# A two-layer transformer kernel: bias by a TensorE product, ScalarE drains of Q, K and V, and another order of the beginning

**Profiler page.** How to read it: one execution, slowest core, us unless ns; L and a number is a source line. 1 busy time by engine, 2 the same in 40 slices (tenths; PEclk the granted TensorE clock), 3 DMA queues, 4 the chain that set the end, 5 groups by cost and what they waited for, 6 DMA issues and landing times.

```text
span 225.9 us, 4025 instructions; the slowest of 8 cores (223.4 to 225.9 us)
## 1 busy us (share of the span) xinstructions
PE 212.6 (94%) x1374; PEld 153.8 (68%) x1374; DVE 159.5 (71%) x482; ACT 140.8 (62%) x299; POOL 71.2 (32%) x88
## 2 busy tenths in 40 slices
PE   6499989999999999999999999999999999798993
PEld 5379767876667556567669659998875665454881
DVE  1298976999979899599544645777889996234551
ACT  2462687678747586796936791397396869475140
POOL 3914618209062200266341612253220007111020
PEclk9799999999999999999999999999999999999998
DMA  5897003000500020023161000000000000100011
GB/s 128 245 225 230 3 3 96 3 1 1 192 6 3 0 74 0 0 73 99 44 176 37 25 0 3 0 0 4 1 1 6 0 1 0 51 0 1 3 44 49
DMA packets 7252, 10.32 MB, mean 46 GB/s; under 512 B 2144, under 2 KB 3760, under 8 KB 7232
## 3 DMA queue, kind: packets, MB, share of 16 engines
q1 hardware_dynamic: 7232, 10.06, 15.5%
HBM read 8.91 MB, written 0.52 MB: 42 GB/s over the span
## 4 chain that ended last, share of the span: by engine, by line
PE 77%; DVE 7%; DMA 6%; ACT 4%; SPq 2%; issue 2%; POOL 0%; DVEq 0%; ACTq 0%
PE scores L896 12%; PE ctx_ps L915 11%; PE work L795 10%; PE work L865 9%; PE work L812 9%; PE work L818 8%; PE work L814 8%; PE scores L901 4%; DMA probs<-in_w 4%; DVE work L1110 3%; DMA QT<-minus_max 2%; PE work L997 1%; ACT QT L609 1%; PE work L998 1%; SPq L444 1%
## 5 line engine op out<-in xcount | busy, mean ns | idle before, releaser
L687 ACT ACTIVATE probs<-scores 128x512 f32<-128x512 f32 (+1 forms) x128 | 66.2, 571 | 24.1 <-PE scores L896 12.7
L896 PE MATMUL scores<-QT,KT 128*128 128x512 f32 (+1 forms) x128 | 46.2, 428 | 1.2 <-DMA QT<-minus_max 1.2
L865 PE MATMUL work<-KT,QT 128*128 128x384 f32 (+11 forms) x144 | 42.2, 380 | 0.9 <-ACT KT L666 0.6
L1110 DVE CUSTOM_DVE_ANT_0 work<-work,seen_sb 128x288 f32<-128x288 f32 (+7 forms) x64 | 34.7, 609 | 2.9 <-PE work L865 2.7
L865 PEld LDWEIGHTS work<-KT,QT 128*128 128x128 f32 x144 | 25.5, 190 | 8.4 <-DVE rowmax L1110 2.0
L915 PE MATMUL ctx_ps<-probs,V 128*32 128x512 f32 (+1 forms) x256 | 29.9, 573 | 0.0
L525 POOL TENSOR_TENSOR rstd<-veps,neghalf 128x1 f32<-128x1 f32 x14 | 7.8, 558 | 65.7 <-DVE veps L1035 65.7
L896 PEld LDWEIGHTS scores<-QT,KT 128*128 128x128 f32 x128 | 23.5, 190 | 7.0 <-DMA QT<-minus_max 2.1
L544 POOL TENSOR_TENSOR rot<-qk,sin_sb 128x160 f32<-128x160 f32 (+1 forms) x24 | 13.8, 593 | 32.4 <-DVE qk L1056 23.3
L1114 DVE TENSOR_REDUCE rowmax<-work 128x2 f32<-128x128 f32 (+7 forms) x48 | 20.0, 464 | 2.8 <-PE work L874 2.6
L812 PE MATMUL work<-w_hi,xT_hi 128*128 128x384 f32 (+1 forms) x64 | 20.3, 334 | 0.7 <-DVE w_lo L1197 0.3
(11 more groups left out here) (124 smaller groups left out, 436.7 us busy)
## 6 DMA issues: line engine op xcount, KB each, us to landing
stage<-in_w SPq DMA_DIRECT2D x6, 384.0 KB, 3.5
stage<-in_wd SPq DMA_DIRECT2D x4, 512.0 KB, 4.3
stage<-in_wf SPq DMA_DIRECT2D x2, 536.0 KB, 5.6
x_sb<-in_x SPq DMA_DIRECT2D x4, 256.0 KB, 5.8
probs<-in_w SPq DMA_DIRECT2D x2, 384.0 KB, 9.0
x_own<-x_sb SPq DMA_DIRECT2D x4, 128.0 KB, 2.7
out_x<-x_own SPq DMA_DIRECT2D x2, 256.0 KB, 2.1
b_sb<-in_b SPq DMA_DIRECT2D x1, 384.0 KB, 8.5
```

What stands on the lines that cost most here:

```text
L687: nc.scalar.activation(probs[:, s % RING, lo:hi], scores[:, s % SCORE_BANKS, lo:hi], ACT.Exp).then_inc(exp_done, 1)
L865: ins = nc.tensor.matmul(bank(unit)[:, 0:len(gs) * keys], QT[:, n % QRING, q, j * P:(j + 1) * P], KT[:, layer, gs[0]:gs[-1] + 1, 0:keys], ...
L896: ins = nc.tensor.matmul(scores[:, s % SCORE_BANKS, lo:hi], KT[:, layer, g, i * P:(i + 1) * P], QT[:, n % QRING, g // 2, lo:hi], start=Tru ...
L1110: drained(nc.vector.tensor_tensor_reduce(bank(unit)[:, 0:keys], bank(unit)[:, 0:keys], seen[:, BANK - keys:BANK], 1.0, MASKED, ALU.add, AL ...
```

**Old kernel.**

| what | value |
|---|---|
| time, median of three runs | 228.49 us (227.62 to 229.18) |
| time of the profiled execution | 227.69 us, span of its slowest core 225.9 us |
| spans of the eight cores | 223.4 to 225.9 us |
| TensorE (PE) busy | 212.6 us, 94% of the span |
| VectorE (DVE) busy | 159.5 us, 71% |
| ScalarE (ACT) busy | 140.8 us, 62% |
| GpSimd (POOL) busy | 71.2 us, 32% |
| PE busy, tenths in 40 slices of 5.6 us | 6499989999999999999999999999999999798993 |
| DMA share, tenths in the same slices | 5897003000500020023161000000000000100011 |

**Task.**

```python
qkv = jnp.einsum('bsh,oh->bso', hidden_states, w_qkv) + b_qkv
qkv = qkv.reshape(B, S, N_KV, Q_PER_KV + 2, HEAD_DIM)
q, k, v = ...                      # 32 query heads, 8 key and value heads of 16
q = _rope(q, cos, sin)             # x * cos + rotate_half(x) * sin
k = _rope(k, cos, sin)
probs = softmax(where(mask, q @ k * SM_SCALE, min))
out = (probs @ v) @ w_dense.T + b_dense
...
x = x + attn_a(layernorm(x))
x = x + ffn(layernorm(x))          # with mixed @ B_w.T * SCALING, the LoRA product
x = x + attn_b(layernorm(x))
x = x + ffn(layernorm(x))
```

**Change tried.** The bias is loaded to two partitions, rows 0 and 32, of a tile that is otherwise zero; ScalarE rounds both, and VectorE turns the second into the rounding rest. A product of ones with this tile opens each of the eight first-layer QKV products and adds the bias in PSUM. ScalarE now drains values, queries and keys of the first layer; VectorE's cosine product reads the PSUM bank. The LoRA matrices are loaded ahead of the second weight chunk, and the LoRA product stands behind the transposition of the first tile. The zero products go from 10 and 8 to 14 and 3, and those ahead of the first maxima are gone. All five order strings change; their beginnings are shown.

```diff
-WARM_START, WARM_SECOND, WARM_MAXIMA = 10, 8, 2
+WARM_START, WARM_SECOND = 14, 3
+BIAS_ROWS = (0, QB)
...
     "tensor": spelled("tensor",
-        "ccddddgwhhhghihhhgicjjjdhjhjjhcdghjjhhkihdgjjhkhhjjjhijhjgmmjjhhkknnjjj..."
+        "cwcdddgdghhhhhihhhgcijjdjhjhhcdgjhjjhhkihdgjjhkhhjjjhjigmmjhjhjnkkhjhjn..."
     "vector": spelled("vector",
-        "ababIIccIIddeafedfdehhhebhhfhhhabcdhhehfcdhhhlfehfd..."
+        "abIcabIIIdecdfedafbeadbhhhhhfhhhecdhhhcfdehhhheffdl..."
     "scalar": spelled("scalar",
-        "IbIbccIIffgfgifwbgcijjIbjjcjgfIijfjjgjjjjijjgjjjnnjj..."
+        "bIcIbIIcddfdfgdgfibgcbwijdjjjcfdgIIijjjffdjjgjjjjjig..."
...
-        b1_sb = sb("b1_sb", [P, QKV])
+        b1_rows = sb("b1_rows", [P, QKV], F32R)
+        ones_sb = sb("ones_sb", [P, P], F32R)
...
+        b1_sb = probs[:, 2:4, :].rearrange("p a c -> p (a c)")[:, 0:QKV]
...
             tile(0)
+            for row in BIAS_ROWS:
+                sp.dma_start(b1_sb[row:row + 1, :], b1.partition_broadcast(1)).then_inc(b1_loaded, 16)
             sp.dma_start(ident_sb[:], ident).then_inc(ident_loaded, 16)
             chunk(0)
+            sp.dma_start(cores_sb, cores_t).then_inc(lora_loaded, 16)
+            sp.dma_start(bw_sb, bw_t).then_inc(lora_loaded, 16)
             chunk(1)
             tile(1)
-            sp.dma_start(b1_sb[:], b1.partition_broadcast(P)).then_inc(b1_loaded, 16)
...
-            sp.dma_start(cores_sb, cores_t).then_inc(lora_loaded, 16)
-            sp.dma_start(bw_sb, bw_t).then_inc(lora_loaded, 16)
...
+            act.wait_ge(b1_loaded, 16 * len(BIAS_ROWS))
+            act.wait_ge(rows_cleared, 1)
+            for row in BIAS_ROWS:
+                nc.scalar.activation(b1_rows[row:row + 1, :], b1_sb[row:row + 1, :], ACT.Copy).then_inc(bias_hi, 1)
...
+                elif kind == "QKV" and not own_tile(at[0]):
+                    n, hf = at
+                    if half_index(n, hf) == 0:
+                        act.wait_ge(values_set, 1)
+                    wait_filled(act, work_filled, step)
+                    nc.scalar.activation(V[:, 0, n, GH * hf:GH * (hf + 1), 0:HD],
+                                         bank(step)[:, QKH:QKH + KH].rearrange("p (g d) -> p g d", d=HD), ACT.Copy)
+                    if half_index(n, hf) >= 2:
+                        act.wait_ge(sin_ready, half_index(n, hf) - 1)
+                    nc.scalar.activation(qk[:, half_index(n, hf) % 2, :], bank(step)[:, 0:QKH], ACT.Copy).then_inc(qk_ready, 1)
...
+                dst = bank(unit)[:, 0:width]
+                if biased:
+                    if unit == FIRST_PRODUCTS[0]:
+                        pe.wait_ge(bias_ready, 2)
+                    nc.tensor.matmul(dst, ones_sb[:], b1_rows[:, first:first + width], start=True, stop=False)
...
-                    if at[:2] == [0, 0]:
-                        keep_warm(WARM_MAXIMA, sel_sb[:], sel_sb[:].unsqueeze(1).to_broadcast([P, BANK // P, P]))
...
-                if not own_tile(n):
-                    wait_filled(dve, work_filled, unit)
-                    bias = b1_sb[:, hf * (QKH + KH):(hf + 1) * (QKH + KH)]
-                    nc.vector.tensor_tensor(V[:, 0, n, GH * hf:GH * (hf + 1), 0:HD],
-                                            src[:, QKH:QKH + KH].rearrange("p (g d) -> p g d", d=HD),
-                                            bias[:, QKH:].rearrange("p (g d) -> p g d", d=HD), ALU.add)
-                    drained(nc.vector.tensor_tensor(qk[:, slot, :], src[:, 0:QKH], bias[:, 0:QKH], ALU.add), unit)
...
+                dve.wait_ge(qk_ready, half_index(n, hf) + 1)
+                if half_index(n, hf) >= 2:
+                    dve.wait_ge(slots_ready, half_index(n, hf) - 1)
+                drained(nc.vector.tensor_tensor(dst, bank(unit)[:, 0:heads * HD].rearrange("p (h d) -> p h d", d=HD), tab, ALU.mult), unit)
...
+            nc.vector.memset(b1_rows[:].bitcast(F32), 0.0).then_inc(rows_cleared, 1)
+            nc.vector.memset(ones_sb[:].bitcast(F32), 1.0).then_inc(bias_ready, 1)
...
+                    if at[0] == 0:
+                        low = slice(BIAS_ROWS[1], BIAS_ROWS[1] + 1)
+                        dve.wait_ge(bias_hi, len(BIAS_ROWS))
+                        nc.vector.tensor_tensor(b1_rows[low, :], b1_sb[low, :], b1_rows[low, :].bitcast(F32),
+                                                ALU.subtract).then_inc(bias_ready, 1)
```

More of the change, by code:

```diff
@@ L202, in takes_part @@
         return (at[0] < FIRST_CHUNKS) == (engine == "vector")
-    if kind == "QKV" and engine == "scalar":
-        return own_tile(at[0])
     if kind == "O" and engine == "vector":
@@ L233 @@
     "tensor": spelled("tensor",
-        "ccddddgwhhhghhihhhgicjjjdhjhjjhcdghjjhhkihdgjjhkhhjjjhijhjgmmjjhhkknnjjjhohomkihjhjhjhjhjjhjdjjjhhkgjjmkihhjjh"
-        "jjhjhkkhjjjhnjnjoojhjjgkkihjjhjhrkjhjjhmjjjsjjhhjjmkknjjjhjjnoojrukkisvJurjjjvjjJjjjmkkjjjsjjCjjjCnkkDmdnoouvJ"
-        "DrGdsCgvuGJDhghhChdhiDhGdhgjGhjjhhjjhijjjhhkhjhjjjhjgkihjjhjhkkjhjjmjhjjhjjhjjhjkkimjjjnnjjkkjjjojjjojjjkkjjjr"
+        "cwcdddgdghhhhhihhhgcijjdjhjhhcdgjhjjhhkihdjgjjhkhhjjjhjigmmjhjhjnkkhjhjnjohomkihhjjhjhjhjjhjdgkhhjjjmkijhhjjjh"
+        "jhkhjjhjhjjnknhojogkijjhhjjjhjjhrjjjhmkkjsjhjjhjrjjhkkijmsnnjjjuvvjjoojjukkjjjJJjjjrkkjmjjsjjjCnjjCkkDmudnoovJ"
+        "DrGdsCgvuGJDhghhChdhiDGhdhgGhjjjhhjijhjjhjhkhjjhjjjhgkihjjjhhkkjhjjhjhjjmjjhjjhjkkijjmjnjjkknjjjojjjojjjkkjjjr"
         "jjjjkkmmnnoosvurJsvuJ"),
     "vector": spelled("vector",
-        "ababIIccIIddeafedfdehhhebhhfhhhabcdhhehfcdhhhlfehfdhhhhhlmmehhlnnhhomhhhhhhfdhhlepmhhhhhfhhnnloqhphhhqrhhmlshh"
-        "mnthnorpqstJrlAJBABsmCCltnmnDEopdeqFJABrDEfstFCdefJAhBhhDEChFdhehDEfFhdehhhhfhhhhhlhhhlhmhhhhmlnnopqrlmmnnopsq"
+        "abIcabIIIdecdfedafbeadbhhhhhfhhhecdhhhcfdehhhheffdlhhhhlemmhhnhhlnhomhhhhhfphdlhhmehhhhhhhqnhlnfophhhhqrmlhshh"
+        "hrmtstnnoplqJJAArBmsBntCClmDEndeopFqJABDrfsECFtdefJAhBhhDEChhFdehDEfFhdehhhhhfhhhhlhhhlhhhmhhmnnlopqrlmmnnopsq"
         "trJstJ"),
     "scalar": spelled("scalar",
-        "IbIbccIIffgfgifwbgcijjIbjjcjgfIijfjjgjjjjijjgjjjnnjjIjifjjjjjjjjjjgjiIjjjfjjjjjnjnjjjjgqijIjjjrqjjjjIjjjjjjnsj"
-        "jIjjnIjjuriqsjujrjjjjjjBBjjjsjjjCjjnCDdnuFqfrDGBdFsCgufGDgBCFdiDfGFdgGjjjjjifjjjjjjjgjijjjjjjjjjjjIIjjjijjnjjj"
-        "jjnjjjjjjjqjjjjjrjjnnsqursu"),
+        "bIcIbIIcddfdfgdgfibgcbwijdjjjcfdgIIijjjffdjgjjjjjigjjjjnnjfjjIijjjjjjdgjjjijjjjIjjIjjjfnnjjjgijjqjjjjjrqjjIjjj"
+        "sjjrjjijjjsjnnjuIIjjjjjujjqjjjrjjBjjjBnjjjsCCDdFnuqfDrGBdCFsgufGDgBCFdiDGfFdgGjjjjijjjfjIIjjjjgijjjjjjjjjjjjjj"
+        "jijjjjjnnjjjjjjjjjqjjjjrjjjnnsqursu"),
     "gpsimd": spelled("gpsimd",
-        "aadddadaeedddIIIeedppIqqIIIIpAAqDdpqADdADdDdIIpqpq"),
+        "aadddaadedddIIIdpIIeqpqIIIeepAAqDdpqADdADdDdIIpqpq"),
     "sync": spelled("sync",
-        "HiiHiiHHiiHiHHHHHiJJiiiiJJJJ"),
+        "iiHHiiHiHHiHHiiHHHiiiiJJJJJJ"),
 }
@@ L382, in program @@
         negmx_ready, router_exp, u_ready = sem("negmx_ready"), sem("router_exp"), sem("u_ready")
+        rows_cleared, bias_hi, bias_ready, qk_ready = sem("rows_cleared"), sem("bias_hi"), sem("bias_ready"), sem("qk_ready")
         dve_mark = sem("dve_mark")
@@ L533, in sine @@
             def sine(n, hf):
-                wait_drained(pool, work_drained, ("QKV", n, hf))
+                if own_tile(n):
+                    wait_drained(pool, work_drained, ("QKV", n, hf))
+                else:
+                    pool.wait_ge(qk_ready, half_index(n, hf) + 1)
                 if half_index(n, hf):
@@ L799, in columns, with product @@
                 return [tile[:, k * P:(k + 1) * P] for k in range(KT_HID)]
-            def product(unit, turned, columns, weights, first, width, source, pieces=slice(0, KT_HID), opens=True, closes=True):
+            def product(unit, turned, columns, weights, first, width, source, pieces=slice(0, KT_HID), opens=True, closes=True,
+                        biased=False):
                 if opens:
                     open_unit(unit)
+                dst = bank(unit)[:, 0:width]
[3 more added lines that the diff above has]
+                    nc.tensor.matmul(dst, ones_sb[:], b1_rows[:, first:first + width], start=True, stop=False)
                 wait_turned(source)
-                dst = bank(unit)[:, 0:width]
                 pieces = range(KT_HID)[pieces]
@@ L812, in product @@
                     nc.tensor.matmul(dst, turned[0][:, k, columns], weights[0][:, k, first:first + width],
-                                     start=(opens and k == pieces[0]), stop=False)
+                                     start=(opens and not biased and k == pieces[0]), stop=False)
                     nc.tensor.matmul(dst, turned[0][:, k, columns], weights[1][:, k, first:first + width], start=False, stop=False)
@@ L832, in qkv @@
                 else:
-                    product(("QKV", n, hf), x, tile_columns(n), w, hf * W_HALF, W_HALF, ("xT", n))
+                    product(("QKV", n, hf), x, tile_columns(n), w, hf * W_HALF, W_HALF, ("xT", n), biased=True)
```

(25 more changed lines are left out.)

**Forecast.** The prediction took input DMA to bound the kernel until 15 us, then TensorE from 17 us. Its terms, -1.4 - 1.05 - 0.6 - 0.7 + 1.4 = -2.35 us, took 228.5 to about 226.1 us, range 223.9 to 229.0.

**Outcome.** The edit cost 1.5% of the run time.

The changed kernel takes 231.50 us (median of four runs, 231.21 to 232.39) against 228.11 us before: 1.0149 times the time, 95% interval 1.010 to 1.0197. It became slower by 1.5%; the forecast was 226.1 us. The profiled execution took 232.39 us, its cores 228.1 to 230.2 us. (Times, ratios and intervals here leave out executions in which a whole die was clocked down; of the last experiment only two executions are left in that way.) In the job that ran the first four experiments the kernel before took 228.28 us, the median of 23 executions.

What follows compares the result with a forecast made beforehand.

Steps and rivals of the forecast that it cites:

- The fillers ahead of the first maxima: Fillers before the first maxima leave TensorE's stream, saving 0.54 + 0.43 + 0.43 = 1.40 us of the chain.
- run through TensorE almost alone: From 17 us TensorE alone nearly makes the chain, full to beyond 140 us, so time cut early stays cut.
- The fall under the first QKV product: TensorE's clock falls under the first two QKV products; 26 matmuls go from 0.18 to about 0.35 us, giving back 4.6 us.
- strongest other way: TensorE idles before the second tile, its clock falls, drains delay first queries: near 231 us; slower by over 1%: 0.13.
- ScalarE's drains as part of the slow case: In the case ending near 231 us, ScalarE's new drains delay the first queries; no separate size given.
- The DMA term: The 384 KB bias no longer precedes the last two weight chunks, 1.5 us; against three more issues, net 0.6 us saved.
- The LoRA product and the new order of the first transpositions: LoRA product moves into TensorE's wait for the second tile, saving 1.05 us; first queries' earlier transposition hides its drain, 0.7 us.
- The bias products: Eight products added to the first-layer QKV, 0.18 us each, cost 1.4 us, all on TensorE.

Runs made afterwards that it cites:

- the last experiment: The changed kernel with both sets of fillers, without its eight bias products: 228.16 and 228.24 us, 1.0009 times the kernel before.
- the first four experiments: Changed kernel with eight fillers ahead of the maxima, 231.29 us; 18 ahead of the second tile, 229.66; both, 228.43; kernel before without maxima fillers, 229.10.

**Why the prediction was wrong.**

The main cause: the change took away fillers, matmuls whose result nobody uses, and TensorE's clock then fell to half twice under real work, on every core of the profiled execution. With both sets of fillers given to the changed kernel and nothing else altered, it took 228.43 us instead of 231.50 us, 1.0008 times the time before (interval 0.998 to 1.0036). By the slowest core that is the whole of the loss; by the mean span of the cores 0.7 us of it stay.

- **The fillers ahead of the first maxima were booked as a saving of 1.40 us, in a sum that took TensorE at its full clock throughout. This is the step that failed.** The chain showed them as 1.40 us, and that was read as their price. Taking only them out of the kernel before made it slower, 229.10 us against 228.28 us (1.0047 times, 1.0018 to 1.0075), with the clock at 0.57 of full instead of 1.00 from 24 to 36 us on one core. The changed kernel ran at half clock from 31 to 37 us on its slowest core. In the changed kernel with 15 more fillers over the idle time ahead of the second tile, and none ahead of the maxima, the fall came on some cores of one execution only: those with the longest fall took 227.1 us and those without it 225.5 us. The size may have been right where the clock holds. Without these fillers, two of 72 core spans of the kernel before belong to cores with a mean clock of 0.997 or more, 223.5 and 223.6 us, against 225.2 us in the mean with them; in the changed kernel with those 15 more, eight of 80 spans, at 0.998 or more, average 225.5 us, against 225.9 us with both sets of fillers. These are few cores, a hint and no more.
- **The chain was said to run through TensorE almost alone from 17 us on.** From 27.39 to 32.72 us it has 4.3 us of ScalarE steps.
- **The fall under the first QKV product was seen, and given too small a chance.** The forecast's own strongest other way said that with fewer fillers ahead of the second tile TensorE would idle, fall under the first QKV products and end near 231 us. It idled 3.6 us, the matmuls took 0.32 us instead of 0.18 us, and the time was 231.5 us. That the end agrees is luck: the forecast priced this fall alone at 4.6 us (26 matmuls from 0.18 to 0.35 us come to 4.4), while covering the idle time with 15 more fillers brought 229.66 us, 1.8 us back, and the second fall made up the rest. The sum nevertheless went by the full clock, although the profile of before showed 0.73 in the very stretch whose fillers were being cut from 8 to 3. In the kernel before, six of the eight cores had fallen there too (0.72 to 0.83 of the full clock from 6 to 12 us), but their wait lay ahead of the eight fillers, which took most of the slow time; in the changed kernel the wait lies between the fillers and the QKV product.
- **ScalarE's drains as part of the slow case were not needed.** They stay in the kernel that is back at 228.43 us. What they cost by themselves no run shows.
- **The DMA term, 0.6 us sooner, had the wrong transfer.** The last weight chunk did leave the chain. But four small issues now stand ahead of the second tile's, which goes out at 4.13 us instead of 2.63 us on the slowest core of each kernel. VectorE starts on the tile 1.4 us later there (10.94 against 9.50 us), 1.0 us later in the mean of the cores. In the changed kernel that tile ends the wait for the first QKV product, whose first matmul, the bias product not counted, starts 1.2 us later in the mean of the cores (14.4 against 13.2 us). The forecast did not ask what would stand ahead of the transfer that ends the next wait.
- **The LoRA product and the new order of the first transpositions, 1.75 us together,** are real in part: with both sets of fillers, and so the clock held, the way from the first QKV matmul to the first score is 0.8 us shorter than before (18.8 against 19.6 us), three bias products included. How that divides is not measured. The later second tile takes 1.0 us back, so that the first score comes at 33.0 us against 32.8 us.
- **The bias products were priced at 1.4 us, 0.18 us each on a full TensorE.** The single price holds (0.17 us), the sum does not: without them the kernel with both sets of fillers had the same ratio to the kernel before in its job (1.0009 against 1.0007), and the mean span of its cores was 0.7 us shorter, in two executions. Why no more than half shows stays open.

The clock's two levels, granted as 0.50 and 1.00 of full, can be read off the matmuls themselves. A QKV matmul of 384 columns of the changed kernel follows the one before it after 0.32 us in the slow stretch and 0.17 us in the fast one, a ratio near two. The Trainium skill, TensorE: Matmul & The Clock Gate, section "Wait — 56ns, not 53.3ns?", gives the start-to-start time as the columns over 1.2 GHz at the low clock, and over 2.4 GHz plus 2.5 ns at the high one; an estimate by that page of the Trainium skill is 0.320 and 0.1625 us here, and the trace agrees to about 0.01 us.

With 18 instead of 3 matmuls of zeros in the idle time, TensorE entered the first QKV product at full clock on all eight cores, against half clock without the added ones. The Trainium skill, TensorE: Matmul & The Clock Gate, Part 1, section "What's actually happening", says that the throttled clock is the default and that activity releases it; these runs agree.

**What to carry to other kernels.**

A matmul that computes nothing can still be what holds the clock: before taking it out, read the granted clock of the stretch and of the work behind it, and price its removal at both levels of the clock (here minus 1.40 us on the chain, plus 0.8 us in truth). When small transfers are put ahead in a queue, price the transfer that will end the next wait, not the one that ended the last. And where the slowest of eight cores sets the time, mending one of two independent falls may show nothing: here mending one of the two alone brought 0.2 us, within the noise, the other 1.8 us, both together 3.1 us.

**What the runs showed of the hardware.**

- The clock fell without a long idle gap. In the changed kernel, ahead of the second fall, TensorE was busy 5.67 of 7 us, and its longest wait was 0.6 us; its products were the small ones of the first maxima. With eight filler products among them it stayed at full on all eight cores.
- Cores that run the same program don't fall alike: with fillers only ahead of the second tile, six cores of one execution had the second fall and two had not, and the spans went from 225.3 to 227.4 us.
- Not all of a fall is paid for. In the kernel before without its fillers ahead of the maxima, core 4 had 0.57 of the full clock over 12 us, 5.2 us of TensorE's work, and the time rose by 0.8 us (228.28 to 229.10 us; 1.1 us by the ratio of 1.0047) with 1.4 us of fillers gone: some 2.2 to 2.5 us show, by an estimate that takes the 1.4 us at its full price. The chain of the kernel before, with 4.3 us of ScalarE steps from 27.39 to 32.72 us, leaves TensorE time there; that the rest of the fall went into it is argued, not measured.
